# Score products over 64 rows instead of 32, with queries masked by odd and even head

### Which function is being tuned?

```
h = (emb[x] @ W + b) * sqrt(512)
q, k = LN(h) @ Wq.T, LN(h) @ Wk.T          # (T, 16 heads, 2, 16)
v    = LN(h) @ Wv.T                        # (T, 16 heads, 32)
p1   = softmax(q1 @ k1.T / 4);  p2 = softmax(q2 @ k2.T / 4)
attn = p1 @ v - lambda_full * (p2 @ v)     # per head
attn = attn * rsqrt(mean(attn^2) + 1e-5) * subln * (1 - LAMBDA_INIT)
h    = h + attn @ Wo.T
h    = h + FFN(LN(h))                      # 512 -> 2 x 1408 -> 512, relu^2 gate, rms norm
```

### What was edited?

A score product now contracts over 64 rows, two heads, instead of 32. The queries are stored twice (q_all has an axis y): for y = 0 the odd heads of the chunk are zero, for y = 1 the even ones, by a column of odd_mask as the scale of ScalarE's copy. So the two products of an S step have rows 0 to 63 and rows 64 to 127, and give heads 0 and 2 of a chunk (y = 0) or heads 1 and 3 (y = 1). UNIT_OF_HEAD gives the place of a head's unit to AV and RB, and head_mask has its columns in that order. q_all is twice as large; w2_hi_a, which later takes its memory, now has 8 blocks of w2 in place of 6, and the third and fourth load of w2 have 2 and 3 blocks in place of 3 and 2. The orders of all engines, the banks and FILL are the same.

```diff
@@ -43,8 +43,9 @@
 AV_BANKS = [5, 6, 5, 6, 5]
 DVE_RESTS = ()
 DVE_NORM_W = ((1, 1), (1, 2))
-W2_PIECES = [(0, 3), (3, 6), (6, 9), (9, KF)]
-KA = 6
+W2_PIECES = [(0, 3), (3, 6), (6, 8), (8, KF)]
+KA = 8
+UNIT_OF_HEAD = [0, 2, 1, 3]
 
 RSTD, AMAX, SCALE, INV, RMS, AMAX2, SCALE2, INV2, VAR, MS, MINUS = range(11)
 
@@ -198,7 +199,7 @@
             [("emb_w", [E1, D]), ("emb_c", [E1, D]), ("emb_ct", [P, KD, E1]), ("g", [E1, 3, D]), ("vecs", [P, TT, E1]), ("vec_t", [E1, TT, P]),
              ("vs", [P, TT, E1]), ("vs_t", [E1, TT, P])],
             [("gated", [P, TT, F])])
-        q_all, k_split, w2_hi_a = shared([("q_all", [P, NCH, T]), ("k_split", [P, NCH, 2, T])], [("w2_hi_a", [P, KA, D], F32R)])
+        q_all, k_split, w2_hi_a = shared([("q_all", [P, NCH, 2, T]), ("k_split", [P, NCH, 2, T])], [("w2_hi_a", [P, KA, D], F32R)])
         d_t, u_sq, w2_hi_b = shared([("d_t", [P, 4, 2, TT, P]), ("u_sq", [P, D])], [("w2_hi_b", [P, KF - KA, D], F32R)])
         probs, iq_t = shared([("probs", [P, SLOTS, 2, T])], [("iq_t", [P, TT, KF, P], F32R)])
         k_all, a_t = sb("k_all", [P, T]), sb("a_t", [P, KD, P])
@@ -207,7 +208,7 @@
         q_t = sb("q_t", [P, TT, KD, P], F32R)
         norm_b = sb("norm_b", [P, F])
         ident = sb("ident", [P, P])
-        half_mask, head_mask = sb("half_mask", [P, 2]), sb("head_mask", [P, HC])
+        half_mask, odd_mask, head_mask = sb("half_mask", [P, 2]), sb("odd_mask", [P, 2]), sb("head_mask", [P, HC])
         idx = sb("idx", [P, TT], I32)
         stats, mv = sb("stats", [P, TT, 6]), sb("mv", [P, TT, 2])
         stats_e, mv_e = sb("stats_e", [E1, 6]), sb("mv_e", [E1, 2])
@@ -320,7 +321,7 @@
                     heads = slice(c0 * HC, (c0 + chunks) * HC)
                     rsqrt(rms[:, i, heads], ms[:, i, heads], chunks * HC, ms_ok, n + 1, rms_ok)
                 elif kind == "QE" and n >= 2:
-                    pool.wait_ge(masks_ok, 2)
+                    pool.wait_ge(masks_ok, 3)
                     pool.wait_ge(k_all_ok, n - 1)
                     for a in range(2):
                         pool.tensor_scalar(k_split[:, n, a, :], k_all[:, :], half_mask[:, a:a + 1], None, ALU.mult).then_inc(k_split_ok, 1)
@@ -390,7 +391,9 @@
                     activation(h[:, n, :], b[0][:, :], ACT.Copy, scale=ROOT_D).then_inc(h_ok, 1)
                 elif kind == "QE":
                     act.wait_ge(q_done, n + 1)
-                    activation(q_all[:, n, :], b[0][:, 0:T], ACT.Copy).then_inc(q_all_ok, 1)
+                    act.wait_ge(masks_ok, 3)
+                    for y in range(2):
+                        activation(q_all[:, n, y, :], b[0][:, 0:T], ACT.Copy, scale=odd_mask[:, y:y + 1]).then_inc(q_all_ok, 1)
                 elif kind == "LM" and n == 1:
                     act.wait_ge(lam_sums, 1)
                     activation(lam_e[:, :], lam_s[:, :], ACT.Exp).then_inc(lam_exp, 1)
@@ -461,7 +464,8 @@
             vec.memset(minus_one[:, :], -1.0).then_inc(half_ok, 1)
             dve.wait_ge(ident_ok, 1)
             vec.tensor_reduce(half_mask[:, :], ident[:, :].rearrange("p (b a s) -> p a b s", b=HC, a=2), AX.XY, ALU.add).then_inc(masks_ok, 1)
-            vec.tensor_reduce(head_mask[:, :], ident[:, :].rearrange("p (b e) -> p b e", b=HC), AX.X, ALU.add).then_inc(masks_ok, 1)
+            vec.tensor_reduce(odd_mask[:, :], ident[:, :].rearrange("p (x y e) -> p y x e", x=2, y=2), AX.XY, ALU.add).then_inc(masks_ok, 1)
+            vec.tensor_reduce(head_mask[:, :].rearrange("p (y x) -> p y x", y=2), ident[:, :].rearrange("p (x y e) -> p y x e", x=2, y=2), AX.X, ALU.add).then_inc(masks_ok, 1)
 
             def c_(i, k):
                 return col[:, i, k:k + 1]
@@ -486,7 +490,7 @@
                     dve.wait_ge(v_done, n + 1)
                     vec.tensor_copy(v[:, n, :], b[0][:, :]).then_inc(v_ok, 1)
                 elif kind == "QE":
-                    dve.wait_ge(masks_ok, 2)
+                    dve.wait_ge(masks_ok, 3)
                     dve.wait_ge(k_done, n + 1)
                     if n < 2:
                         for a in range(2):
@@ -639,7 +643,7 @@
                     if held and held[0] == "QK":
 
                         if held[2] == 0:
-                            pe.wait_ge(q_all_ok, held[1] + 1)
+                            pe.wait_ge(q_all_ok, 2 * (held[1] + 1))
                         else:
                             pe.wait_ge(*((k_split_ok, 2 * (held[1] + 1)) if held[1] < 2 else (k_all_ok, held[1] - 1)))
                     elif held and held[0] != "WU" and not same_sum:
@@ -689,12 +693,12 @@
                     matmul(b[0][:, :], vs_t[:, n, :], g[:, 2, :], start=True, stop=True).then_inc(v_done, 1)
                 elif kind == "S":
                     i, m = divmod(n, HH)
-                    c = 2 * m // HC
-                    pe.wait_ge(q_all_ok, c + 1)
+                    c, y = divmod(m, 2)
+                    pe.wait_ge(q_all_ok, 2 * c + y + 1)
                     pe.wait_ge(k_split_ok, 2 * (c + 1))
                     for s in range(2):
-                        rows = slice((2 * m + s) % HC * VD, ((2 * m + s) % HC + 1) * VD)
-                        last = matmul(b[s][:, :], q_all[rows, c, i * P:(i + 1) * P], k_split[rows, c, :, :].rearrange("p a t -> p (a t)"),
+                        rows = slice(s * 2 * VD, (s + 1) * 2 * VD)
+                        last = matmul(b[s][:, :], q_all[rows, c, y, i * P:(i + 1) * P], k_split[rows, c, :, :].rearrange("p a t -> p (a t)"),
                                       start=True, stop=True)
                     last.then_inc(scored, 1)
                 elif kind == "DT":
@@ -710,14 +714,14 @@
                     c = n % NCH
                     for j in range(TT):
                         for r in range(HC):
-                            hd, rows = HC * c + r, slice(r * VD, (r + 1) * VD)
-                            last = matmul(b[0][rows, c % 2 * P:(c % 2 + 1) * P], v[:, j, hd * VD:(hd + 1) * VD], d_t[:, (2 * n + r // 2) % 4, r % 2, j, :],
+                            hd, u, rows = HC * c + r, UNIT_OF_HEAD[r], slice(r * VD, (r + 1) * VD)
+                            last = matmul(b[0][rows, c % 2 * P:(c % 2 + 1) * P], v[:, j, hd * VD:(hd + 1) * VD], d_t[:, (2 * n + u // 2) % 4, u % 2, j, :],
                                           start=(j == 0), stop=(j == TT - 1))
                     last.then_inc(av_done, 1)
                 elif kind == "SQ":
                     i, c0, chunks = NORMS[n]
                     pe.wait_ge(u_sq_ok, n + 1)
-                    pe.wait_ge(masks_ok, 2)
+                    pe.wait_ge(masks_ok, 3)
                     for k in range(chunks):
                         last = matmul(b[0][:, T + k * HC:T + (k + 1) * HC], u_sq[:, (c0 + k) * P:(c0 + k + 1) * P], head_mask[:, :], start=True, stop=True)
                     last.then_inc(ssq_done, 1)
@@ -726,7 +730,7 @@
                     pe.wait_ge(rms_ok, n + 1)
                     for k in range(chunks):
                         for r in range(HC):
-                            hd = (c0 + k) * HC + r
+                            hd = (c0 + k) * HC + UNIT_OF_HEAD[r]
                             last = matmul(b[0][r * VD:(r + 1) * VD, k * P:(k + 1) * P], rms[:, i, hd:hd + 1].to_broadcast([P, VD]), ident[:, :],
                                           start=True, stop=True)
                     last.then_inc(rms_turned, 1)
```

### Where does the old version spend its time?

How to read it: one execution, slowest core, us unless ns; L and a number is a source line. 1 busy time by engine, 2 the same in 40 slices (tenths; PEclk the granted TensorE clock), 3 DMA queues, 4 the chain that set the end, 5 groups by cost and what they waited for, 6 DMA issues and landing times.

```text
span 140.2 us, 2061 instructions; the slowest of 8 cores (132.6 to 140.2 us)
## 1 busy us (share of the span) xinstructions
PE 120.3 (86%) x641; PEld 73.0 (52%) x641; DVE 75.1 (54%) x166; ACT 70.7 (50%) x213; POOL 82.9 (59%) x88
## 2 busy tenths in 40 slices
PE   0199889999889389999699999778999999979990
PEld 0176455644434144337173453455478988858870
DVE  1311607467798944839372991573157435695402
ACT  0311223947686486660865625482229287775600
POOL 1600300496799868299809844596899999805000
PEclk9999999999999955555955556999999999999999
DMA  2342999999999999999996126052170500000101
GB/s 28 88 110 43 280 251 313 330 280 323 274 294 288 296 322 304 297 331 213 290 338 258 64 14 210 0 141 88 14 210 0 149 1 5 0 0 2 75 0 75
DMA packets 14486, 23.13 MB, mean 165 GB/s; under 512 B 1440, under 2 KB 6560, under 8 KB 14476
## 3 DMA queue, kind: packets, MB, share of 16 engines
q1 hardware_dynamic: 9004, 14.25, 34.9%
q0 software_dynamic: 4704, 8.73, 22.9%
q10 hardware_dynamic: 768, 0.03, 0.3%
HBM read 22.48 MB, written 0.52 MB: 164 GB/s over the span
## 4 chain that ended last, share of the span: by engine, by line
PE 65%; DMA 10%; DVE 10%; POOL 6%; issue 3%; ACT 3%; SPq 0%; ACTq 0%; DVEq 0%; POOLq 0%
PE scores L697 12%; PE bank L737 7%; PE bank L705 6%; DMA weights<-wq_t 5%; PE bank L673 5%; PE scores L753 4%; PE scores L754 4%; PE bank L769 3%; PE bank L770 3%; PE bank L754 3%; PE bank L753 3%; DMA vecs<-emb,idx 3%; POOL w_lo L336 3%; PE bank L714 3%; DVE probs L519 2%
## 5 line engine op out<-in xcount | busy, mean ns | idle before, releaser
L401 ACT ACTIVATE probs<-scores,neg_max 128x256 f32<-128x256 f32 x64 | 29.4, 480 | 14.6 <-DVE neg_max L508 8.5
L336 POOL TENSOR_TENSOR w_lo<-w,w_hi 128x512 fp32r<-128x512 f32 (+1 forms) x24 | 28.8, 1216 | 0.0
L697 PE MATMUL scores<-k_split,q_all 32*128 32x512 f32 x64 | 23.0, 829 | 5.0 <-ACT probs L401 4.6
L508 DVE TENSOR_REDUCE neg_max<-scores 128x4 f32<-128x1024 f32 x16 | 19.4, 1220 | 13.8 <-PE scores L697 13.8
L330 POOL TENSOR_TENSOR ratio<-sums,minus_one 128x2 f32<-128x2 f32 x16 | 11.6, 726 | 16.1 <-ACT probs L401 16.1
L519 DVE SCALAR_TENSOR_TENSOR probs<-probs,ratio 128x256 f32<-128x256 f32 x32 | 19.9, 662 | 0.4
L705 PEld LDWEIGHTS bank<-ident,probs 128*128 128x128 f32 x64 | 9.7, 182 | 10.5 <-issue 7.7
L705 PE MATMUL bank<-ident,probs 128*128 128x128 f32 x64 | 13.9, 349 | 0.8 <-ACT d_t L406 0.7
L406 ACT ACTIVATE d_t<-bank 128x512 f32<-128x512 f32 x16 | 9.6, 598 | 9.5 <-PE bank L705 9.5
L401 ACT ACTIVATION_READ_ACCUMULATOR probs<-scores,neg_max 128x1 f32 x64 | 13.6, 213 | 0.0
L697 PEld LDWEIGHTS scores<-k_split,q_all 32*128 32x128 f32 x64 | 6.0, 229 | 10.7 <-ACT probs L401 6.5
(11 more groups left out here) (143 smaller groups left out, 207.9 us busy)
## 6 DMA issues: line engine op xcount, KB each, us to landing
w<-w_t SPq DMA_DIRECT2D x4, 1024.0 KB, 24.8
w_hi<-w_t POOLq DMA_DIRECT2D x4, 1024.0 KB, 21.1
weights<-w_t SPq DMA_DIRECT2D x3, 768.0 KB, 24.3
w<-w_t SPq DMA_DIRECT2D x2, 768.0 KB, 31.5
w_hi<-w_t POOLq DMA_DIRECT2D x2, 768.0 KB, 38.4
w_hi_a<-w_t POOLq DMA_DIRECT2D x2, 768.0 KB, 4.9
weights<-wq_t SPq DMA_DIRECT2D x2, 512.0 KB, 7.4
weights<-wk_t SPq DMA_DIRECT2D x2, 512.0 KB, 7.6
```

Of the source, the lines that this page charges most:

```text
L336: pool.tensor_tensor(low, raw, high.bitcast(F32), ALU.subtract).then_inc(lo_ok, 1)
L401: activation(probs[:, n % SLOTS, a, :], b[0][:, a * T:(a + 1) * T], ACT.Exp, bias=neg_max[:, n, a:a + 1], accum_out=sums[:, n, a:a + 1]).t ...
L508: vec.tensor_reduce(neg_max[:, 2 * n:2 * n + 2, :].rearrange("p u a -> p (u a)"), scores[n % 2][:, :].rearrange("p (a t) -> p a t", a=4), ...
L697: last = matmul(b[s][:, :], q_all[rows, c, i * P:(i + 1) * P], k_split[rows, c, :, :].rearrange("p a t -> p (a t)"), start=True, stop=True)
```

### How long did it take before?

| what | value |
|---|---|
| median time (3 runs) | 140.21 us (140.01 to 140.73) |
| profiled execution, slowest core (core 2), span | 140.2 us |
| spans of the 8 cores | 132.6 to 140.2 us |
| PE busy | 120.3 us (86%) |
| DVE busy | 75.1 us (54%) |
| ACT busy | 70.7 us (50%) |
| POOL busy | 82.9 us (59%) |
| score products on PE (L697), 64 records | 23.0 us busy, mean 829 ns |
| granted TensorE clock, core 2, 50 to 65 us | 0.50, PE busy 15.00 of 15 us |
| the same, 65 to 70, 70 to 85, 85 to 90 us | 0.84, 0.50, 0.84 |
| the same, 20 to 45 us and 90 to 140 us | 1.00 |

### What happened to the run time?

Change in run time: -5.7%.

The changed kernel takes 132.11 us (131.92 to 132.39, 4 runs) against 140.47 us (140.01 to 143.58, 4 runs) for the kernel before in the same comparison: ratio 0.9432, 95% interval 0.9364 to 0.9501. It is faster by 5.7%; 131.0 us were forecast. The ratio is taken from the fast runs alone, which is why it is not quite the quotient of the two medians (0.9405).

A forecast was written before the change was run, and what follows sets the result against it. The prediction took TensorE at its lower clock to set the attention stage's pace, then VectorE at about 2.75 us a pair. It summed 140.2 - 6.6 - 3.5 + 0.9 = 131.0 us, range 126.5 to 137.0.

The forecast's parts named there:

- Busy is not enough: Attention stage: TensorE busy all through 50 to 65 us yet kept 0.50; products over 32 rows count as weak activity.
- the gain behind 49.56 us alone: Attention stage: on the slowest core score pairs take 2.07 to 2.08 us from 49.56 us on; gains were forecast there.
- attention steps, pair 8 to 15: Attention stage at the high clock: nine pairs gain 0.7 us each, 6.6 us in all.
- projections, products with v and transposes behind them: Projections, AV and transposes then run at the low clock were to give about 3.5 us.
- lost overlap of pairs 0 and 1: Neighbouring pairs 0 and 1, overlapping on four row groups, would run one after the other: about +0.9 us.
- queries copied twice: Four added ScalarE copies of about 0.4 us, said to lie off the path.
- the first fall: Clock fall behind TensorE's idle time of 2.71 us: it stays, but should end within some microseconds.

### Why was the prediction right?

**The main cause.** The change made the kernel faster (132.11 us after 140.47 us) because score products over 64 rows, two at a time, let TensorE's clock return to 2.4 GHz and stay there, where products over 32 rows, two at a time, held it at 1.2 GHz. (A pair below is the two score products of one step; pairs are counted from 0 to 15 in TensorE's order.) With only the rows put back to 32 and all other parts of the change kept, the kernel took 141.06 us beside 140.79 us for the kernel before; the mean clock of its four slowest cores was 0.887 to 0.899, where the changed kernel has 0.961 to 0.987 on all. Whether it is the rows of each product that count, or the rows in use at one time, is not shown: behind a fall no run had four score products over 32 rows side by side.

**Busy is not enough.** The prediction argued that TensorE sat at half of its clock although it was never idle (15.00 us busy in 50 to 65 us), so that something other than idle time had to count. It held. With 32 rows in pairs 7 to 10 only, TensorE was busy 9.00 of the 9 us from 55 to 64 us and kept 0.50; in the changed kernel it was just as busy from 52 to 58 us at 0.50, and then had 0.99. The Trainium skill, page "TensorE: Matmul & The Clock Gate", section "Part 1: The HAM clock gate (the "warmup" mystery)", says that the granted share of the clock is set by how busy the engine has been recently. Its two levels, 1.2 and 2.4 GHz, agree with this case. If busy time alone were meant, the 9 us above would speak against it, and the measurement decides: how many rows the products use counts too.

**The rows, and not their values.** With queries and keys all zero, and the products over 64 rows kept, the kernel took 131.38 us and had clocks of 0.972 to 1.000. So the masking costs nothing in this respect, and the half of each weight tile that the mask sets to zero keeps the clock up all the same.

**Where the gain lies.** The prediction put the gain behind 49.56 us alone, where the clock had first fallen, and took a product over 64 rows to be as long as one over 32. Both held: 1.13 us for a pair at 2.4 GHz and 2.08 us at 1.2 GHz with either. With 32 rows in the first seven pairs, where the clock is high in any case, the kernel took 131.70 us. With 32 rows in pairs 7 to 10 it took 134.59 us, in pairs 11 to 15 it took 136.77 us. Taken from 132.11 us these are losses of 2.5 and 4.7 us, 7.2 us together of some 9 us for all pairs. The kernels did not all run on one chip, and the sum is good to about 2 us only: with each time divided by that of the kernel before on its own chip, the losses are 1.8 and 3.1 us of 8.2 us. What is missing may be that a longer first stretch makes the second one worse, which no run tests alone.

**The sum, term by term** (between the profiled executions, whose spans differ by 10.1 us; the prediction had 9.2 us). Pair 8 is the first one behind TensorE's idle time of 2.71 us, at 49.56 us before and 50.34 us after.

| term | forecast | measured |
|---|---|---|
| attention steps, pair 8 to 15 | 6.6: nine steps of 0.7 | 7.27: seven steps, 3.18 us each after 4.22 us |
| projections, products with v and transposes behind them | 3.5 | 3.62 |
| lost overlap of pairs 0 and 1 | -0.9 | -0.72, of 0.78 at that place |
| queries copied twice | 0 | 0 visible; eight copies of 0.48 us in place of four of 0.38 us |

The Trainium skill, page "TensorE: Matmul & The Clock Gate", section "Why this matters for your kernels", says that products sliced at 32 partitions land in separate row groups and run concurrently. The trace agrees: the four products of pairs 0 and 1 took 1.27 us on four row groups, little more than the 1.13 us of one pair, and 1.99 us once each used two of them.

**Steps that were wrong inside a sum that held.** The attention term was worked out as nine pairs that fall from a pace of 3.48 us to about 2.75 us, set by VectorE. There are only seven steps from pair 8 to pair 15, and before the change they cost 4.22 us on average, since the products with v, the norm's products, the projections and idle time stand between some of them; 3.48 us was the pace of those with only transposes and one unread product between them. The changed kernel's mean is 3.18 us, with the rest of the fall in it. So the number of steps was too high and the gain of each too low (0.7 us, measured 1.04 us), and the two errors nearly cancelled. VectorE doesn't set the pace either: it still waited 7.7 us for score products. With the remaining fall filled, the mean step is 2.90 us ((70.53 - 50.23) / 7), and the chain of waits from 52 to 72 us runs over GpSimd for some 70% of it: 39.8% splits of weights, 16.4% the norm's powers, 14.7% the softmax's 1/sum behind them.

The 3.5 us for projections, products with v and transposes were an estimate that no rows were added up for: the prediction set beside it that two cores differ by 7.6 us in span for 14 us less at the lower clock, which prices the clock as a whole and not this part. Its nearness to the 3.62 us measured is partly luck.

**The fall that stayed.** The prediction said that the first fall stays, behind an idle time of 2.71 us that VectorE and GpSimd cause, and ends within some microseconds. It held. The chain of waits of the changed kernel ahead of pair 8 runs through three splits of weights (3.96 us) and the 1/sum behind them (0.85 us) on GpSimd, and then through two mixes of the softmaxes (1.90 us) and a maximum of scores (1.15 us) on VectorE. The fall came on all eight cores in the profiled execution, and the clock was back by about 58 us; before, it was back only after 64 us on the slowest core. With that idle time filled by eleven more unread products, no core fell and the kernel took 129.62 us.

**Why the time is 1.1 us above the forecast.** The prediction started from the profiled span of the kernel before, 140.2 us, as if it were its time of 140.21 us. In every execution whose spans are on record the time is 1.8 us more than the longest span: 131.92 and 130.1 us for the changed kernel, and the same 1.8 us in 18 further executions of the kernel before. So the profiled execution of the kernel before took about 142.0 us (its own time is not on record), in the upper part of its range, and the forecast of 131.0 us was that of a span, 132.8 us as a time. The measured gain between the two spans, 10.1 us, is 0.9 us more than the 9.2 us forecast. The two errors work against each other and leave 131.9 us, the time of the changed kernel's profiled execution; between the medians the gain is 8.4 us.

**The slowest of eight.** Before the change all cores fell near 50 us, but how long the clock then stayed down, and whether a short second fall became a long one, differed from core to core: spans of 132.6 to 140.2 us in one execution. The time is the slowest core's, and 21 of 22 recorded executions of the kernel before took 140.0 us or more. By the medians of the dies, 135.2 and 135.0 us before and 129.2 and 129.0 us after, a typical core gained 6.0 us in these two executions; the other 4.1 us of the 10.1 us are the tail that went away, as the spans then lay between 128.1 and 130.1 us. What decides on one core that the clock comes back and on another that it doesn't, at almost the same instants, is left open.

### What carries over to other kernels?

Where TensorE shows a granted clock of 0.50 although it is busy, look at how many rows its products use: two at a time over 32 rows held the clock down here, two at a time over 64 rows brought it back with products of the same length, with a zero mask on the small operand to keep the result the same. The cost is that products over 32 rows of neighbouring steps can no longer overlap on four row groups (0.72 us here). Look for the idle time that made the clock fall first as well; filling most of 2.71 us of it was worth another 2.5 us (3.2 us when each kernel is set beside the kernel before on its own chip). And read all cores: when a fall may be short or long by luck, the slowest of eight pays for the long one nearly every time.

### What did the hardware show that was not expected?

- Products over 64 rows of zeros kept the clock up as those with live values did: mean clocks of 0.972 to 1.000.
- The same idle time does not always make the clock fall. Ahead of pair 8 it was 2.71 us in every core of the kernel with 32 rows in pairs 11 to 15, and seven cores fell while core 3 kept 1.00 from 46 to 58 us.
- An idle time of 1.07 us was followed by a fall on seven cores when the products beside it used 32 rows (the eighth had 0.69 us and fell too), and on none in the changed kernel, where they used 64. With 32 rows in all pairs it was again followed by a fall on all six cores that had it, and the core with 0.84 us instead kept 1.00. So the lengths of the idle times don't sort the cores by themselves.
- In the kernel with 32 rows in pairs 11 to 15 the second fall lasted a few microseconds on six cores and about 13 us on two, although core 0 (short) and core 1 (long) had started pair 13 at 64.42 and 64.47 us.
